# Reordering the opening of a fused cross-attention and expert kernel

### Which function is being tuned?

```python
def block(x, ctx):                       # x (64,128,128), ctx (64,77,64)
    xn = layernorm(x)
    q = heads(xn @ Wq + bq); k = heads(ctx @ Wk + bk); v = heads(ctx @ Wv + bv)   # 16 heads of 8
    a = softmax(q @ k.T / sqrt(8)) @ v
    x = x + tanh(g_xattn) * (concat(a) @ Wo + bo)
    h = layernorm(x)
    p = softmax(h @ Wg + bg); top-2 of 8 experts, their weights made to sum to 1
    y = sum over the two experts e:  w_e * (gelu(h @ W1[e] + b1[e]) @ W2[e] + b2[e])
    return x + tanh(g_ffn) * y
```

### What was edited?

ScalarE keeps the four loads of the key and value weights; the other eight weight loads go to SP's queue, behind the first loads of context and x. VectorE clears the first half of `km` ahead of `v_pairs`; GpSimd clears `v_rest` and the second half of `km`. The ones of `v_rest` are written in step -2. TensorE starts after the first memset of VectorE (the ones column of `ctx_rows`) instead of after the tenth. The 16 key transfers of the first quad are issued ten from SP's queue and six from ScalarE's. In steps below 0 VectorE does norms and first statistics ahead of its work on keys and values.

```diff
+        cleared = sem("cleared")
+        FIRST_MASKS = 10
@@ SyncE @@
             def mask_keys(c, u):
                 sp.wait_ge(k_done, c + 1)
-                if c < 2:
-                    sp.wait_ge(masks_made, 11 + c)
+                if c == 0:
+                    sp.wait_ge(masks_made, 6)
+                elif c == 1:
+                    sp.wait_ge(cleared, 2)
                 else:
                     sp.wait_ge(s_done, 8 * (c - 1))
-                for h in range(HEADS):
+                for h in range(FIRST_MASKS if c == 0 else HEADS):
                     rows = slice(h * DK, (h + 1) * DK)
                     sp.dma_start(km[rows, u, ...], kst[rows, u, ...]).then_inc(km_in[u], 16)
...
                 if c == 0:                                   # place_values
                     sp.wait_ge(masks_made, 9)
+                    sp.wait_ge(cleared, 1)
...
             load_ctx(0, 0)
             load_x(0)
             load_ctx(1, 1)
+            sp.dma_start(wq[:, :], Wq).then_inc(q_weights_in, 16)
+            (bq_col, gate, gate, wo, bo_rows, wg, bg_rows likewise)
@@ GpSimd, behind its first five constants @@
+            nc.gpsimd.memset(v_rest[:, :, :, :, :], 0.0).then_inc(cleared, 1)
+            nc.gpsimd.memset(km[:, 1, :, :, :, :].bitcast(F32), 0.0).then_inc(cleared, 1)
@@ ScalarE @@
-            act.dma_start(wq[:, :], Wq).then_inc(q_weights_in, 16)
-            (bq_col, gate, gate, wo, bo_rows, wg, bg_rows likewise)
+            def first_masks():
+                act.wait_ge(k_done, 1)
+                act.wait_ge(masks_made, 6)
+                for h in range(FIRST_MASKS, HEADS):
+                    rows = slice(h * DK, (h + 1) * DK)
+                    act.dma_start(km[rows, 0, ...], kst[rows, 0, ...]).then_inc(km_in[0], 16)
...
+                if isinstance(k, int) and k == -2:           # behind the value copies of the step
+                    first_masks()
@@ VectorE @@
             nc.vector.memset(moments[:, :, :], 1.0).then_inc(masks_made, 1)
+            nc.vector.memset(km[:, 0, :, :, :, :].bitcast(F32), 0.0).then_inc(masks_made, 1)
             nc.vector.memset(v_pairs[:, :, :, :, :], 0.0).then_inc(masks_made, 1)
-            nc.vector.memset(v_rest[:, :, :, :, :], 0.0).then_inc(masks_made, 1)
-            dve.wait_ge(masks_made, 6)
+            dve.wait_ge(masks_made, 7)
             nc.vector.memset(pairs[0:HI, :, 2], 1.0).then_inc(masks_made, 1)
             nc.vector.memset(pairs[HI:128, :, 3], 1.0).then_inc(masks_made, 1)
-            dve.wait_ge(const_made, 5)
-            dve.wait_ge(masks_made, 7)
-            nc.vector.tensor_copy(v_rest[... ones ...], restmask[...]).then_inc(masks_made, 1)
-            for half in range(2):
-                nc.vector.memset(km[:, half, :, :, :, :].bitcast(F32), 0.0).then_inc(masks_made, 1)
-            nc.vector.memset(chosen[:, XB, :], 0.0).then_inc(masks_made, 1)
+            def rest_masks():
+                dve.wait_ge(const_made, 5)
+                dve.wait_ge(cleared, 1)
+                nc.vector.tensor_copy(v_rest[... ones ...], restmask[...]).then_inc(masks_made, 1)
+                nc.vector.memset(chosen[:, XB, :], 0.0).then_inc(masks_made, 1)
...
+                if k < 0:
+                    norms()
+                    first_stats()
+                    keys_values()
+                else:
+                    keys_values()
+                    norms()
+                if k == -2:
+                    rest_masks()
...
-                if has(k, -2):                               # bn_stats, now first_stats()
...
+                if k >= 0:
+                    first_stats()
@@ TensorE @@
             pe.wait_ge(const_made, 2)
-            pe.wait_ge(masks_made, 10)
+            pe.wait_ge(masks_made, 1)
             steps(pe, step)
```

More of the change, by code:

```diff
@@ L427, in _ @@
             load_ctx(1, 1)
+            sp.dma_start(wq[:, :], Wq).then_inc(q_weights_in, 16)
+            with nc.allow_non_contiguous_dma("one bias per partition"):
+                sp.dma_start(bq_col[:, :], bq.rearrange("(p a) -> p a", a=1)).then_inc(q_weights_in, 16)
+            sp.dma_start(gate[:, 0:1], g_xattn.partition_broadcast(128)).then_inc(gates_done, 16)
+            sp.dma_start(gate[:, 1:2], g_ffn.partition_broadcast(128)).then_inc(gates_done, 16)
+            sp.dma_start(wo[:, :], Wo).then_inc(gates_done, 16)
+            sp.dma_start(bo_rows[:, :], bo.partition_broadcast(T)).then_inc(gates_done, 16)
+            sp.dma_start(wg[:, :], Wg).then_inc(wg_in, 16)
+            sp.dma_start(bg_rows[:, :], bg.partition_broadcast(T)).then_inc(wg_in, 16)
             for c in range(QUADS):
@@ L612, in _ @@
             act.dma_start(wv_in[DC:DC + 1, :], bv.rearrange("(a n) -> a n", a=1)).then_inc(kv_weights_in, 16)
-            act.dma_start(wq[:, :], Wq).then_inc(q_weights_in, 16)
[L614 to L621, removed]
+            def first_masks():
[3 more added lines that the diff above has]
+                    rows = slice(h * DK, (h + 1) * DK)
+                    act.dma_start(km[rows, 0, :, :, h % CH, 0:KV].bitcast(F32).rearrange("p t j k -> p (t j) k"),
+                                  kst[rows, 0, :, :].bitcast(F32).rearrange("p t (j k) -> p (t j) k", k=KV)
+                                  ).then_inc(km_in[0], 16)
             def scale_projection():
@@ L766, in _ @@
             nc.vector.memset(pairs[HI:128, :, 3], 1.0).then_inc(masks_made, 1)
-            dve.wait_ge(const_made, 5)
-            dve.wait_ge(masks_made, 7)
[L769 to L772, removed]
-            for half in range(2):
-                nc.vector.memset(km[:, half, :, :, :, :].bitcast(F32), 0.0).then_inc(masks_made, 1)
-            nc.vector.memset(chosen[:, XB, :], 0.0).then_inc(masks_made, 1)
+            def rest_masks():
+                dve.wait_ge(const_made, 5)
+                dve.wait_ge(cleared, 1)
+                nc.vector.tensor_copy(
+                    v_rest[:, :, :, :, :].rearrange("p u b x (c s d) -> p (u b x) c s d", s=2, d=PAIR)[:, :, :, 1],
+                    restmask[:, :].rearrange("p (c d) -> p c d", d=PAIR).unsqueeze(1).broadcast_to(
+                        [RR, 2 * CB * 2, CH, PAIR])).then_inc(masks_made, 1)
+                nc.vector.memset(chosen[:, XB, :], 0.0).then_inc(masks_made, 1)
             made = [0]
@@ L935, in places, with keys_values @@
                                             ALU.add).then_inc(route, 1)
+                def keys_values():
+                    if has_quad(k):
+                        c, _, phase = quad(k, u, turn)
+                        buf = 1 - u // CB
+                        if phase == 1:
+                            dve.wait_ge(kh_done, c + 1)
+                            nc.vector.tensor_tensor(kst[:, buf, 1, :], misc_ps[:, 0:CB * KV], kst[:, buf, 0, :].bitcast(F32),
+                                                    ALU.subtract).then_inc(k_done, 1)
+                        if phase == 2:
+                            dve.wait_ge(v_ps, c + 1)
+                            if c >= 1:
+                                dve.wait_ge(v_in[(c - 1) % 2], ((c - 1) // 2 + 1) * V_IN)
+                            nc.vector.tensor_copy(v_rows[HI:KV, :, :, :, :].rearrange("p b x s (c d) -> p (b x s) c d", c=CH),
+                                                  misc_ps[HI:KV, :].rearrange("p (a d c) -> p a c d", d=DK, c=CH)).then_inc(v_rows_done, 1)
@@ new lines, in norms @@
+                def norms():
+                    if has_norm(k):
+                        at(dve, var_done, k + 1)
+                    if has(k, -1):
+                        dve.wait_ge(stats1_done, k + 2)
+                        nc.vector.sem_inc(dve_passed)
+                        nc.vector.bn_aggr(moments[:, 1, :], stats1[:, :]).then_inc(moments1_done, 1)
+                    if has(k, 4):
+                        dve.wait_ge(stats2_done, k - 3)
+                        nc.vector.sem_inc(dve_passed)
+                        nc.vector.bn_aggr(moments[:, 0, :], stats2[:, :]).then_inc(moments2_done, 1)
+                    if has_norm(k):
+                        if has(k, -1):
+                            dve.wait_ge(moments1_done, k + 2)
+                        if has(k, 4):
+                            dve.wait_ge(moments2_done, k - 3)
+                        if isinstance(k, int) and k == -1:
+                            dve.wait_ge(masks_made, 4)
+                        nc.vector.sem_inc(dve_passed)
+                        nc.vector.tensor_tensor(mean_var[:, k + 1, :, :], moments[:, :, :],
+                                                zero_eps[:, :].unsqueeze(1).broadcast_to([T, 2, 2]), ALU.add).then_inc(var_done, 1)
@@ L937, in step, with first_stats @@
+                def first_stats():
+                    if has(k, -2):
+                        if u == XB - 2:
+                            dve.wait_ge(x_in, turn * 16 + 32)
+                        if has(k, -1):
+                            dve.wait_ge(moments1_done, k + 2)
```

(5 more changed lines are left out.)

### What does the profiler show before the change?

How to read it: one execution, slowest core, us unless ns; L and a number is a source line. 1 busy time by engine, 2 the same in 40 slices (tenths; PEclk the granted TensorE clock), 3 DMA queues, 4 the chain that set the end, 5 groups by cost and what they waited for, 6 DMA issues and landing times.

```text
span 725.6 us, 21361 instructions
## 1 busy us (share of the span) xinstructions
PE 634.9 (88%) x6078; PEld 551.9 (76%) x6078; DVE 524.3 (72%) x1893; ACT 434.7 (60%) x1090; POOL 431.2 (59%) x564
## 2 busy tenths in 40 slices
PE   2699999999999999999999879999999999999300
PEld 1478777777787777777777679989999999999300
DVE  6276678888788777777887757776666667666298
ACT  2266677677776777776767757655555555555100
POOL 1244434357776777777767777777777755555300
PEclk9999999999999999999999979999999999999855
DMA  3112551172342222311225223344333322222399
GB/s 91 24 30 50 144 161 24 25 177 45 56 89 49 69 42 43 76 39 34 45 43 83 43 62 89 86 119 110 88 87 91 87 76 80 76 76 73 110 325 290
DMA packets 112574, 61.82 MB, mean 85 GB/s; under 512 B 62738, under 2 KB 106132, under 8 KB 112500
## 3 DMA queue, kind: packets, MB, share of 16 engines
q1 hardware_dynamic: 94096, 38.72, 23.9%
q0 software_dynamic: 8640, 17.78, 7.5%
q10 hardware_dynamic: 9764, 4.47, 2.1%
HBM read 30.33 MB, written 24.07 MB: 75 GB/s over the span
## 4 chain that ended last, share of the span: by engine, by line
PE 74%; DVE 11%; issue 6%; DMA 4%; SPq 2%; ACT 1%; DVEq 1%; POOL 0%; POOLq 0%; ACTq 0%
PE pair_ps L1384 15%; PE pair_ps L1231 7%; PE av_ps L1248 6%; PE s_ps L1198 5%; PE s_ps L1221 5%; PE s_ps L1368 4%; PE s_ps L1369 4%; PE s_ps L1370 4%; PE av_ps L1245 4%; PE misc_ps L1313 3%; PE pair_ps L1291 2%; DMA late<-routed 2%; PE misc_ps L1274 2%; DVE xs L1152 2%; PE misc_ps L1349 2%
## 5 line engine op out<-in xcount | busy, mean ns | idle before, releaser
L591 POOL DMA_INDIRECT expert_out<-late,row_now x142 | 142.5, 1004 | 68.3 <-DVE late L1126 31.4
L740 ACT ACTIVATE late<-s_ps,late 128x256 f32<-128x256 f32 x284 | 111.4, 476 | 72.7 <-PE s_ps L1370 71.6
L577 POOL DMA_INDIRECT routed<-nrow x128 | 130.6, 1021 | 33.3 <-issue 31.2
L1384 PE MATMUL pair_ps<-late 128*128 128x128 f32 x1136 | 138.4, 275 | 0.3 <-ACT late L740 0.3
L1384 PEld LDWEIGHTS pair_ps<-late 128*128 128x128 f32 x1136 | 133.0, 192 | 0.6 <-ACT late L740 0.5
L546 POOL TENSOR_TENSOR rstd<-mean_var,half_power 128x2 f32<-128x2 f32 (+1 forms) x69 | 49.5, 717 | 135.1 <-DVE mean_var L974 134.1
L827 DVE TENSOR_REDUCE mx<-s_ps 128x8 fp32r<-128x616 f32 x128 | 102.2, 798 | 23.1 <-PE s_ps L1198 21.5
L646 ACT ACTIVATE pt<-pair_ps 128x512 f32<-128x512 f32 x128 | 76.4, 597 | 44.9 <-PE pair_ps L1231 42.3
L1368 PE MATMUL s_ps<-km 128*128 128x256 f32 x284 | 87.1, 307 | 0.0
L1231 PE MATMUL pair_ps<-ident,p 128*128 128x128 f32 x512 | 81.3, 282 | 0.7 <-ACT pt L646 0.7
L1370 PE MATMUL s_ps<-km 128*128 128x256 f32 x284 | 81.2, 286 | 0.0
(11 more groups left out here) (194 smaller groups left out, 1430.8 us busy)
## 6 DMA issues: line engine op xcount, KB each, us to landing
late<-routed SPq DMA_DIRECT2D x71, 129.0 KB
late<-expert_out SPq DMA_DIRECT2D x16, 512.0 KB, 5.9
km<-kst SPq DMA_DIRECT2D x256, 19.2 KB
xs<-in_x SPq DMA_DIRECT2D x8, 512.0 KB
arena<-in_L_ffn_W SPq DMA_DIRECT2D x2, 2048.0 KB, 9.8
out_x<-xs ACTq DMA_DIRECT2D x16, 256.0 KB, 6.0
expert_out<-late,row_now POOLq DMA_INDIRECT x142
v_rest<-v_rows SPq DMA_DIRECT2D x128, 3.2 KB
```

The source lines that it names most:

```text
L577: nc.gpsimd.indirect_dma_start(out=routed, out_offset=bass.IndirectOffsetOnAxis(ap=nrow[:, d, c, D + 1:D + 2].bitcast(I32), axis=0), in_=n ...
L591: nc.gpsimd.indirect_dma_start(out=expert_out, out_offset=bass.IndirectOffsetOnAxis(ap=row_now[:, u, s_:s_ + 1], axis=0), in_=yb[:, u, s_, ...
L740: nc.scalar.activation(hT[:, v, c, :], st_ps[:, v, c // 2, (c % 2) * TILE:(c % 2 + 1) * TILE], ACT.Gelu_apprx_tanh, bias=wbuf[:, v, O_B1 + ...
L1384: last = nc.tensor.matmul(pair_ps[:, u, s_ * D:(s_ + 1) * D], hT[:, u, c, s_ * 128:(s_ + 1) * 128], wbuf[:, u, O_W2 + c * D:O_W2 + (c + 1) ...
```

### What were the times without the change?

| | us |
|---|---|
| median of 3 runs | 728.61 (727.49 to 729.49) |
| profiled execution, its own time | 727.39 |
| span of its profile | 725.6 |
| TensorE (PE) busy | 634.9 (88%) |
| VectorE (DVE) busy | 524.3 (72%) |
| ScalarE (ACT) busy | 434.7 (60%) |
| GpSimd (POOL) busy | 431.2 (59%) |
| mean granted clock of TensorE | 0.963 of full |

### What was predicted before the run?

TensorE was taken to wait in the opening and set the pace after it; query path to 18.3 us plus 1.40 of projection put first scores near 19.7, a gain of 6.8, so 721.8 us, range 718.8 to 725.2.

### Did it help?

The kernel now needs 1.0% less time.

| | before | after |
|---|---|---|
| median of 5 runs, us | 728.34 (726.01 to 729.49) | 720.49 (719.28 to 721.80) |
| ratio, 95% interval | | 0.9898 (0.9875 to 0.9921) |
| span of the profile, us | 725.6 | 718.3 |
| mean granted clock of TensorE | 0.963 | 0.961 |

The kernel is faster by 1.0%, some 7.4 us by the ratio. The next fence is the timeline of the changed kernel; its lines answer to the earlier trace rows (start, duration, engine, line, what, and in brackets the idle before and its releaser).

A forecast was written before the change was run, and what follows sets the result against it.

The forecast's parts named there:

- a gain of 6.8 us, to 721.8: Whole kernel: first scores near 19.7 us instead of 26.47, the lead kept to the end; faster had chance 0.88.
- the end of the first keys at 7.7 us: Opening: with masks no longer awaited and the key clear first, the first keys come at about 7.7 us, an estimate.
- not near 4: Opening: TensorE's first transposes start near 4 us, when the context has landed, instead of 7.35.
- Ten issues were to take 7.4 us: Key path: SP's ten key-transfer issues, following the first keys at 7.7 us, take 7.4 us.
- The 2.3 us to land: Key path: after SP's ten issues the transfers need some 2.3 us to land, so keys are there at 17.4.
- the key path then would not end last: Opening: the query path is longer, 18.3 us against 17.4 for the keys.
- the forecast counted 2.4 as not hidden: Query path: of ScalarE's six issues, 4.4 us, 2.4 are not hidden beside the first norm, giving 18.3 us.
- 19.7 was forecast: First scores: query path at 18.3 us, then the second keys' projection of 1.40 us, so a start near 19.7.
- TensorE set the pace from there: Behind the first scores: 74% of the chain of waits is TensorE's own work, so an earlier start shifts the rest.
- The case against the forecast: Hand-over to experts: transfers or GpSimd do not come forward, giving back all 6.8 us, leaving 728.6; within 0.3% had 0.09.

### Why was the prediction right?

**The main cause.** The kernel became faster because its first attention scores start 5.90 us earlier, 20.57 us instead of 26.47, and everything behind them starts earlier by that much or somewhat more (5.9 to 7.5 us). The forecast was a gain of 6.8 us, to 721.8, and the measured median is 720.49, 1.0% below the kernel before. Three parts of the change made it together, and none is spare: with the clearing put back alone the scores started at 24.21, with the sixteen key transfers on one queue again at 22.48, with the weight loads back on ScalarE at 22.43, and those kernels took 0.9963, 0.9935 and 0.9938 of the time before, against 0.9898 for the whole. The three losses in first scores, 3.64, 1.91 and 1.86 us, add up to 7.4 and not to 5.90, since a part counts only where the others have shortened the path beside it: the weight loads moved alone, in the kernel before, left the scores at 26.47.

**The keys.** The forecast put the end of the first keys at 7.7 us; they ended at 9.22 (8.74 + 0.48). The step that was off is the landing of the small weight loads, for which the forecast had no wait. The key projection could have started when ScalarE's copy of the context ended, near 4.9, but waited until 6.88 for the last bias row, which needed 4.07 us from its issue. With the load of x held back until these loads had landed, the projection started at 4.94 and the keys ended at 7.62. So 1.6 us of the forecast's gain was lost to transfers under way at the same time. That x, 512 KB, is the one that counts is argued: the run held back the eight other weight loads too. That 7.62 then meets the forecast is in part chance: the transposes started at 3.25 us and not near 4, and ScalarE's table load (until 4.45) and a clear on VectorE (until 7.10), for neither of which the forecast had a term, used that up.

**The queue.** Ten issues were to take 7.4 us and took 7.64. The 2.3 us to land that the forecast put behind the last issue's end were too many: from there to the scores it was 1.72 us in the kernel before (24.75 to 26.47) and 1.67 with all sixteen on one queue. That the key path then would not end last was right: the scores of the changed kernel wait for no transfer, and with all sixteen issues on one queue they waited 3.79 us for it.

**The query.** Of six issues on ScalarE, 4.4 us, the forecast counted 2.4 as not hidden. Taking these six away let the second keys' projection start at 17.29 instead of 19.25, and as the keys came 0.30 earlier in that run too, 1.7 us were not hidden. This gave back 0.7 of the 1.5 that the keys lacked, so the scores came at 20.57 where 19.7 was forecast.

**What is behind the first scores.** The forecast had TensorE set the pace from there, so that the lead stays. It did: 13.46 us to the third scores in both kernels, 360.77 and 360.52 from there to the last but one. That the first of these stretches is equal in both is in part chance: over the eight traces of this study, of the kernel before, the changed one and the variants, it took 13.45 to 15.17 us. The case against the forecast, that the hand-over to the experts is paced by something that does not come forward, did not come about: the first tile starts 6.50 us earlier. Beyond it the changed kernel's profile gains 0.9 us more because TensorE waited 1.0 us for rows of tiles, and 2.0 to 3.0 in the seven other traces. I read that part as the scatter of one profile and not as an effect of the order, which is argued and not shown. The time from the first tile to the start of the last group of matmuls was 251.6 to 253.5 us in these eight traces. So the opening gave 0.9 us less than forecast; that the whole measured 7.4 and not near 5.9 comes from behind the opening or from scatter, and the forecast had a term for neither.

**What stays open.** The ratio's interval allows a gain of 5.7 to 9.1 us; 5.9 to 6.5 of it are shown in the traces, and whether the rest is more than scatter the runs do not tell. The early norms were not tried alone. In the changed kernel the normed and transposed row is there at 15.57 us and ScalarE turns to it at 17.28, so they had 1.7 us to spare; that is argued from the trace, not shown. Nor was another split tried. SP's ten issues ended at 16.89 us; with the 1.7 us to land from above, the keys were there near 18.6 (estimate), 2.0 us before the scores, so fewer than six issues on ScalarE might have been better.

### What carries over to other kernels?

In an opening, find for each engine what ended its wait, and follow both inputs of the first large matmul back to the start: a part that shortens the path that ends first gains nothing by itself (0.9993 here for the weight loads alone) and counts once the other is short. Issuing transfers from a second engine moves cost onto that engine's own work, so the split is read from when both inputs arrive. A small load that gates the first matmul belongs ahead of a large one that nobody needs yet, but a lead of 1.5 us drowns in this kernel's scatter of some 2.5 us from run to run.

### What did the runs show of the hardware?

**TensorE's short durations come late, and not at a fixed place.** Twelve score matmuls take 1.15 us in the opening and 0.70 later. The record of the granted clock in each trace begins where they shorten: in the kernel before at 37.3 us, 10.9 after the first scores; with the change at 30.9, 10.4 after; in two executions of the same kernel, with the clearing put back, at 40.8 and at 36.0, with TensorE busy 11.73 of the 12.40 us before 36.6 in both. In seven of the eight traces it was 10.4 to 12.1 us after the first scores, in one 16.6. The later of the two executions lost 1.9 us by it at the fourth scores. These are the busy times around that place in the first and the second of these executions:

```profile
24.20:36.60 12.40, 11.73 (x73) 9.01 (x72) 5.91 (x14) 5.32 (x14) 4.03 (x15) 1.00 0.15 22
36.60:41.00 4.40, 4.40 (x30) 3.67 (x27) 1.82 (x6) 2.09 (x5) 1.52 (x4) 1.00 0.20 33
```

```profile
24.20:36.60 12.40, 11.73 (x74) 9.17 (x74) 5.92 (x14) 5.34 (x15) 4.04 (x15) 1.00 0.15 22
36.60:41.00 4.40, 4.28 (x48) 3.41 (x52) 3.29 (x10) 2.99 (x8) 2.10 (x5) 1.00 0.20 33
```

The granted clock reads 1.00, the upper of the two levels (2.4 GHz), in all four stretches, though the same 4.40 us hold 30 matmuls in one and 48 in the other. That is because the record holds nothing ahead of 40.8 us in the first and 36.0 in the second, and the table counts time without a record as full clock. So in an opening the 1.00 of a table says nothing, and the level is to be read from durations; that TensorE was at the lower one (1.2 GHz) until then is inferred from them. The Trainium skill (TensorE: Matmul & The Clock Gate, Seeing it yourself) warns that records of the clock gate have been unreliable on this chip. At this place the traces do not bear that out: in all eight the record begins within 0.4 us of where the durations shorten.

**GpSimd clears as fast as VectorE here.** The half key buffer, 128x2496 in fp32, took 2.18 us on GpSimd and 2.14 on VectorE, with both engines clearing side by side, and 2.14 when VectorE cleared alone. From the changed kernel:

```profile
1.53 2.14 DVE L780 MEMSET km<- 128x2496 f32 x1 [0.49 <-issue]
...
4.25 2.18 POOL L525 MEMSET km<- 128x2496 f32 x1
```
